# A new order of the steps in a fused cross-attention and feed-forward kernel

### Which function is being tuned?

```
x = x + xattn0(layernorm(x), ctx)   # 16 heads of 64, 77 keys, relative positions:
      attn  = hq.hk + skew(hq.head_r) + hk.ub + skew(head_r.vb);  /sqrt(128); mask; softmax
      out   = (attn @ hv) * sigmoid(q @ head_w);  out @ Wo + q;  layernorm * g + b
x = x + ffn0(layernorm(x))          # rounded activations and ternary weights:
      down(silu(gate(x)) * up(x)), inner width 512
x = x + xattn1(layernorm(x), ctx)   # gelu(x @ ctx.T) @ ctx
x = x + moe(layernorm(x))           # t + sum over 8 experts of w_e * (silu(t@ew1_e+eb1_e)@ew2_e+eb2_e),
                                    # weights: softmax over the top 2 of router logits
```

### What does the change do?

Only the list of steps differs. The steps are the same, the instructions of each are the same, and only their order on the engines changes; waits follow from the steps. Here is the part around the first score tile and the part around the last, cut from the two lists.

```diff
@@ first part @@
-hb0 ha0 bd0 bd1 hb1 bd2 bd3 ha1 bd4 bd5 ha2 hb2 bd6 ms0 bd7 bd8 bd9 hb3 bd10 ha3 bd11 bd12 qw0 ha4 bd13 bd14 rd0 hb4 bd15 ha5 bd16 hb5 c0 rd1 bd17 mx0 bd18 bd19 ex0 rd2 ha6 bd20 bd21 hb6 c1 bd22 mx1 rd3 bd23 bd24 vi0 vi1 ha7 ex1 bd25 nm0 hb7 bd26 c2 bd27 nm1 pt0 bd28 mx2 bd29 hb8 ha8 bd30 rd4 bd31 hb9 ex2 c3 ha9 nm2 pu0 mx3 pt1 pu1
+hb0 ha0 bd0 bd1 bd2 hb1 ha1 bd3 ms0 bd4 hb2 bd5 ha2 bd6 bd7 bd8 ha3 bd9 hb3 bd10 bd11 hb4 bd12 bd13 ha4 bd14 rd0 bd15 bd16 rd1 hb5 ha5 bd17 bd18 qw0 rd2 bd19 hb6 bd20 rd3 c0 vi0 vi1 ha6 bd21 mx0 ex0 bd22 bd23 c1 mx1 bd24 nm0 ex1 c2 bd25 hb7 bd26 pt0 pu0 mx2 bd27 ha7 nm1 ex2 c3 pt1 mx3 hb8 nm2 ha8 ex3 bd28 pv0 pu1
...
@@ around the last score tile @@
-c13 ft2 fs1 rd14 pu9 fd2 ft3 pt10 mx13 rd15 fd3 fn1 gs0 ex13 c14 mx14 gx0 c15 gn0 mx15 fi1 pu10 sp0 pv9 ex14 ex15 gh0 nm11 pv10 nm12 go0 fx1 rs0 nm13 pt11 fq1 pu11 fg4 pv11 vi3 rx0 fg5 rn0 pt12 pu12 nm14 rh0 ya2 fh4 m0.0
+c13 fd1 ft2 yn1 rd15 fh3 pt10 fs1 fd2 ex12 mx13 ft3 fn1 nm11 ex13 pv9 c14 fd3 pu10 gs0 pt11 fi1 mx14 pu11 pv10 xb2 fx1 gx0 c15 mx15 nm12 nm13 fq1 ex14 gn0 sp0 ex15 gh0 pv11 vi3 pt12 ya2 nm14 pu12 go0 fg4 rs0 pt13 pu13 yx2 pv12 yn2 fh4 fg5 ft4 pv13 fs2 rx0 fh5 fg6 rn0 pt14 fd4 pu14 nm15 ft5 fg7 fn2 pv14 fh6 rh0 m0.0
...
```

More of the change, by code:

```diff
@@ L68 @@
 ORDER = """
-hb0 ha0 bd0 bd1 hb1 bd2 bd3 ha1 bd4 bd5 ha2 hb2 bd6 ms0 bd7 bd8 bd9 hb3 bd10 ha3 bd11 bd12 qw0 ha4 bd13 bd14 rd0 hb4 bd15 ha5 bd16 hb5 c0 rd1 bd17 mx0 bd18 bd19 ex0 rd2 ha6 bd20 bd21 hb6 c1 bd22 mx1 rd3 bd23 bd24 vi0 vi1 ha7 ex1 bd25 nm0 hb7 bd26 c2 bd27 nm1 pt0 bd28 mx2 bd29 hb8 ha8 bd30 rd4 bd31 hb9 ex2 c3 ha9 nm2 pu0 mx3 pt1 pu1 bd32 bd33 pv0 rd5 ex3 pt2 pv1 bd34 bd35 pu2 nm3 hb10 bd36 bd37 pv2 c4 ha10 rd6 mx4 bd38 bd39 pt3 hb11 ex4 bd40 rd7 bd41 c5 mx5 ha11 pu3 nm4 bd42 bd43 pv3 ex5 c6 bd44 pt4 bd45 xb0 ha12 ya0 pu4 hb12 nm5 mx6 yx0 bd46 rd8 bd47 c7 ex6 mx7 hb13 ha13 yn0 bd48 nm6 rd9 bd49 pv4 bd50 bd51 bd52 pt5 hb14 bd53 fs0 fn0 c8 mx8 rd10 ha14 bd54 fi0 ex7 bd55 hb15 ex8 c9 bd56 ha15 pu5 rd11 mx9 nm7 bd57 pt6 fx0 nm8 ex9 pv5 bd58 bd59 c10 bd60 mx10 bd61 bd62 nm9 pu6 bd63 ex10 fq0 c11 nm10 fg0 rd12 pt7 pv6 mx11 pu7 fh0 fg1 pt8 rd13 ft0 pv7 vi2 pu8 ya1 fg2 fh1 pt9 fd0 ft1 yx1 xb1 c12 yn1 fd1 mx12 fg3 ex11 fh2 fh3 pv8 ex12 c13 ft2 fs1 rd14 pu9 fd2 ft3 pt10 mx13 rd15 fd3 fn1 gs0 ex13 c14 mx14 gx0 c15 gn0 mx15 fi1 pu10 sp0 pv9 ex14 ex15 gh0 nm11 pv10 nm12 go0 fx1 rs0 nm13 pt11 fq1 pu11 fg4 pv11 vi3 rx0 fg5 rn0 pt12 pu12 nm14 rh0 ya2 fh4 m0.0 pt13 rl0 ft4 fh5 pv12 pu13 m0.1 pt14 rw0 nm15 fd4 xb2 m0.2 fg6 pu14 ft5 rb0 m0.3 yx2 n0.0 fg7 m0.4 pv13 yn2 fh6 sp1 fh7 fs2 m0.5 ft6 n0.1 pt15 m0.6 fd5 ft7 fn2 pu15 fd6 m0.7 fd7 fi2 fx2 gs1 n0.2 xb3 pv14 m0.8 fq2 m0.9 fg8 pv15 gx1 fg9 m0.10 gn1 fh8 m0.11 gh1 n0.3 fh9 m0.12 ya3 ft8 go1 rs1 fg10 fd8 yx3 m0.13 ft9 fh10 n0.4 m0.14 fd9 yn3 ft10 fs3 rx1 n0.5 fg11 m0.15 rn1 fn3 n0.6 fd10 fi3 rh1 m1.0 fh11 n0.7 fx3 ft11 rl1 m1.1 m1.2 fq3 fd11 m1.3 m1.4 rw1 m1.5 gs2 fg12 m1.6 rb1 gx2 n1.0 n1.1 fh12 gn2 m1.7 fg13 m1.8 gh2 m1.9 n1.2 go2 ft12 fh13 m1.10 rs2 fg14 n1.3 ft13 m1.11 rx2 fg15 fd12 n1.4 fh14 m1.12 rn2 n1.5 m1.13 rh2 m1.14 m1.15 fd13 fh15 ft14 rl2 n1.6 m2.0 m2.1 fd14 m2.2 m2.3 ft15 m2.4 m2.5 rw2 fd15 gs3 m2.6 m2.7 n1.7 gx3 rb2 m2.8 m2.9 n2.0 gn3 n2.1 m2.10 gh3 n2.2 m2.11 go3 m2.12 rs3 n2.3 m2.13 rx3 n2.4 m2.14 n2.5 rn3 m2.15 n2.6 rh3 m3.0 m3.1 rl3 m3.2 n2.7 m3.3 m3.4 m3.5 m3.6 rw3 m3.7 m3.8 rb3 m3.9 n3.0 m3.10 n3.1 m3.11 m3.12 n3.2 m3.13 n3.3 m3.14 m3.15 n3.4 n3.5 n3.6 n3.7
@@ new lines @@
+hb0 ha0 bd0 bd1 bd2 hb1 ha1 bd3 ms0 bd4 hb2 bd5 ha2 bd6 bd7 bd8 ha3 bd9 hb3 bd10 bd11 hb4 bd12 bd13 ha4 bd14 rd0 bd15 bd16 rd1 hb5 ha5 bd17 bd18 qw0 rd2 bd19 hb6 bd20 rd3 c0 vi0 vi1 ha6 bd21 mx0 ex0 bd22 bd23 c1 mx1 bd24 nm0 ex1 c2 bd25 hb7 bd26 pt0 pu0 mx2 bd27 ha7 nm1 ex2 c3 pt1 mx3 hb8 nm2 ha8 ex3 bd28 pv0 pu1 bd29 bd30 pt2 bd31 pv1 rd4 pu2 bd32 nm3 bd33 rd5 hb9 bd34 ha9 bd35 pv2 pt3 pu3 bd36 bd37 hb10 rd6 c4 ha10 bd38 bd39 mx4 pv3 rd7 ex4 c5 ya0 bd40 xb0 bd41 nm4 hb11 bd42 ha11 bd43 mx5 bd44 yx0 bd45 c6 ex5 bd46 nm5 rd8 ha12 pt4 hb12 yn0 mx6 bd47 c7 bd48 rd9 pu4 bd49 pt5 hb13 mx7 fs0 ha13 bd50 ex6 bd51 rd10 ha14 bd52 pu5 hb14 nm6 fn0 bd53 ex7 c8 fi0 bd54 mx8 pv4 bd55 fx0 bd56 rd11 c9 bd57 mx9 nm7 bd58 ha15 ex8 hb15 ex9 bd59 c10 bd60 mx10 nm8 bd61 nm9 pt6 bd62 bd63 pu6 ex10 pv5 fq0 c11 nm10 fg0 rd12 pt7 pv6 pu7 fh0 mx11 fg1 pt8 ft0 pv7 vi2 pu8 ya1 fg2 rd13 fh1 pt9 fh2 xb1 fd0 rd14 ft1 c12 mx12 fg3 pv8 yx1 pu9 ex11 c13 fd1 ft2 yn1 rd15 fh3 pt10 fs1 fd2 ex12 mx13 ft3 fn1 nm11 ex13 pv9 c14 fd3 pu10 gs0 pt11 fi1 mx14 pu11 pv10 xb2 fx1 gx0 c15 mx15 nm12 nm13 fq1 ex14 gn0 sp0 ex15 gh0 pv11 vi3 pt12 ya2 nm14 pu12 go0 fg4 rs0 pt13 pu13 yx2 pv12 yn2 fh4 fg5 ft4 pv13 fs2 rx0 fh5 fg6 rn0 pt14 fd4 pu14 nm15 ft5 fg7 fn2 pv14 fh6 rh0 m0.0 pt15 fi2 m0.1 fd5 pu15 ft6 fx2 xb3 rl0 m0.2 pv15 fq2 fh7 m0.3 rw0 fd6 ya3 fg8 m0.4 rb0 ft7 n0.0 yx3 fg9 m0.5 fh8 sp1 fd7 gs1 m0.6 ft8 n0.1 fh9 m0.7 fg10 ft9 m0.8 n0.2 gx1 yn3 fh10 fd8 m0.9 gn1 fs3 fg11 fd9 m0.10 gh1 m0.11 n0.3 ft10 fh11 go1 m0.12 rs1 n0.4 fn3 fi3 ft11 fd10 m0.13 n0.5 fd11 fx3 m0.14 gs2 rx1 n0.6 fq3 m0.15 rn1 n0.7 gx2 rh1 m1.0 m1.1 rl1 m1.2 m1.3 gn2 m1.4 m1.5 rw1 m1.6 m1.7 fg12 rb1 gh2 m1.8 n1.0 fg13 fh12 n1.1 m1.9 m1.10 n1.2 fh13 go2 rs2 m1.11 m1.12 ft12 fg14 m1.13 ft13 fd12 fh14 rx2 n1.3 n1.4 fg15 m1.14 fd13 rn2 n1.5 rh2 m1.15 fh15 m2.0 rl2 ft14 n1.6 m2.1 m2.2 fd14 ft15 m2.3 m2.4 rw2 m2.5 fd15 m2.6 m2.7 gs3 n1.7 m2.8 gx3 m2.9 rb2 n2.0 gn3 m2.10 m2.11 gh3 n2.1 m2.12 go3 rs3 n2.2 m2.13 m2.14 n2.3 rx3 n2.4 m2.15 rn3 n2.5 n2.6 m3.0 rh3 m3.1 m3.2 rl3 m3.3 n2.7 m3.4 m3.5 m3.6 m3.7 rw3 m3.8 m3.9 rb3 m3.10 m3.11 n3.0 m3.12 m3.13 n3.1 m3.14 m3.15 n3.2 n3.3 n3.4 n3.5 n3.6 n3.7
```

### What did one profiled run look like?

The page is one execution under the profiler, slowest core; times in us unless marked ns, Lnnn a source line. Parts: engine busy times, 40 slices in busy tenths (PEclk is TensorE's granted clock), DMA queues, the critical chain, the costliest instruction groups (busy, mean ns, idle before and its releaser), DMA issues.

```text
span 392.7 us, 8373 instructions
## 1 busy us (share of the span) xinstructions
PE 363.8 (93%) x3018; PEld 273.2 (70%) x3018; DVE 247.7 (63%) x742; ACT 250.6 (64%) x511; POOL 140.1 (36%) x138
## 2 busy tenths in 40 slices
PE   8989789699999999998998489999999999999996
PEld 7687345345685656576664478987788878898795
DVE  1498425347534876998999578764886675454334
ACT  1445476157755486777884688869987886475540
POOL 0082000116442568266667664731641130112000
PEclk9999999799999999999999879999999999999999
DMA  7905365999896749779944100000000000000000
GB/s 256 396 16 162 110 240 191 199 228 258 234 242 158 184 122 264 186 185 218 195 109 150 63 3 1 2 0 2 1 28 3 0 3 0 28 3 0 29 0 27
DMA packets 57707, 44.10 MB, mean 112 GB/s; under 512 B 36180, under 2 KB 46812, under 8 KB 57411
## 3 DMA queue, kind: packets, MB, share of 16 engines
q1 hardware_dynamic: 50968, 38.98, 38.2%
q10 hardware_dynamic: 6699, 4.60, 3.8%
HBM read 21.65 MB, written 21.92 MB: 111 GB/s over the span
## 4 chain that ended last, share of the span: by engine, by line
PE 76%; DVE 8%; ACT 6%; DMA 3%; issue 3%; POOL 2%; ACTq 2%; SPq 0%; DVEq 0%; POOLq 0%
PE ps L1170 13%; PE ps L984 9%; PE ps L1010 8%; PE ps L1048 7%; PE ps L1153 4%; PE ps L1032 4%; PE ps L963 4%; PE ps L1155 4%; PE ps L968 3%; PE ps L1154 3%; PE ps L923 2%; PE ps L1012 2%; DMA RP<-in_ew 2%; PE ps L1074 2%; DVE RS L762 1%
## 5 line engine op out<-in xcount | busy, mean ns | idle before, releaser
L432 POOL TENSOR_TENSOR RS<-RS,mx 128x1232 f32<-128x1232 f32 x16 | 36.0, 2249 | 82.3 <-DVE mx L768 82.3
L1170 PEld LDWEIGHTS ps<-RE,RP 128*128 128x128 f32 x512 | 60.7, 192 | 2.7 <-issue 1.0
L1170 PE MATMUL ps<-RE,RP 128*128 128x128 f32 x512 | 62.0, 276 | 0.0
L668 ACT ACTIVATE RP<-ps,RL 128x512 f32<-128x512 f32 x64 | 43.9, 687 | 22.6 <-PE ps L1155 22.2
L889 DVE SCALAR_TENSOR_TENSOR x<-ps,RL,x 128x128 f32<-128x128 f32 x128 | 35.9, 343 | 30.9 <-PE ps L1170 29.9
L1010 PE MATMUL ps<-keysA,qT 128*128 128x512 f32 (+1 forms) x96 | 43.7, 536 | 3.9 <-DVE RS L762 3.7
L984 PEld LDWEIGHTS ps<-RP 64*64 64x64 f32 x1024 | 30.5, 136 | 23.7 <-issue 18.2
L984 PE MATMUL ps<-RP 64*64 64x140 f32 x1024 | 41.7, 295 | 3.0 <-ACT RP L503 1.6
L436 POOL TENSOR_TENSOR RS<-RS,fac 128x1232 f32<-128x1232 f32 x16 | 36.0, 2250 | 22.5 <-DVE fac L778 22.0
L762 DVE TENSOR_TENSOR RS<-ps,RS 128x512 f32<-128x512 f32 (+1 forms) x48 | 26.8, 582 | 22.3 <-PE ps L1012 16.6
L1048 PE MATMUL ps<-outV,RT 128*128 128x128 f32 (+1 forms) x320 | 39.1, 277 | 1.5 <-DVE y L786 1.2
(11 more groups left out here) (152 smaller groups left out, 697.0 us busy)
## 6 DMA issues: line engine op xcount, KB each, us to landing
skew_scratch<-RP SPq DMA_DIRECT2D x64, 280.0 KB, 2.9
RS<-skew_scratch SPq DMA_DIRECT2D x32, 308.0 KB, 5.5
vo_scratch<-RW ACTq DMA_DIRECT2D x1, 2464.0 KB
outV<-vo_scratch SPq DMA_DIRECT2D x4, 576.0 KB, 6.3
x<-in_x SPq DMA_DIRECT2D x4, 256.0 KB, 9.1
RE<-in_ew SPq DMA_DIRECT2D x1, 1024.0 KB, 4.9
RP<-in_ew SPq DMA_DIRECT2D x1, 1024.0 KB, 7.0
out<-x SPq DMA_DIRECT2D x4, 256.0 KB, 2.3
```

The lines of the kernel that those rows point to most:

```text
L432: nc.gpsimd.tensor_tensor(s_heads(t), s_heads(t), wide(mx, t), ALU.subtract).then_inc(sm_sub, 1)
L668: nc.scalar.activation(ehT[:, k, :], ps[:, e1_bank(g, k), :], ACT.Silu, bias=eb1[:, k:k + 1]).then_inc(eh_done, 1)
L1170: last = nc.tensor.matmul(ps[:, e2_bank(g, e), D * k:D * k + D], ehT[:, 2 * e + i, P * k:P * k + P], ew2[:, 2 * e + i, :], start=(i == 0), ...
```

### What were the times without the change?

| | |
|---|---|
| time, median of 3 runs | 396.41 us (394.71 to 396.65) |
| the profiled execution | 394.71 us, span 392.7 us |
| TensorE matmul busy | 363.8 us (93%) |
| VectorE, ScalarE, GpSimd busy | 247.7 (63%), 250.6 (64%), 140.1 us (36%) |
| DMA | 44.10 MB, mean 112 GB/s |
| chain that ended last | TensorE 76%, VectorE 8%, ScalarE 6%, DMA 3% |
| band matmuls (`bd`, L984) | 41.7 us busy, 1024 passes |
| score matmuls (`c`, L1010) | 43.7 us busy, 96 passes |

### What was expected?

TensorE, busy 363.8 of 392.7 us, was taken as the bound, so only its idle time and low clock could change. 396.4 - 5.2 (wait and clock at tile 0) + 1 (close reads) = 392.2 us, range 387.5 to 397.5.

### Faster or slower?

Slower: a run takes 0.81% more time than it did.

The changed kernel takes 398.74 us, median of 20 executions (396.71 to 400.98), against 396.34 us for the kernel before (393.9 to 396.86, 20 executions). The ratio is 1.0081, 95% interval 1.0058 to 1.0104: slower by 0.8%, where 392.2 us and a gain were forecast. The profiled execution took 398.56 us, with a span of 396.8 us.

A forecast was written before the change was run, and what follows sets the result against it.

The forecast's parts named there:

- 3.2 us wait: Tile 0 of the attention: TensorE stands still inside c0 for the skewed scores; moved work was to remove all 3.2 us.
- 2 us of low clock: Behind the wait in c0, until 80 us: TensorE at clock 0.50 to 0.53, costing some 2 us, to be removed.
- the gain of 5.2 us: At tile 0: 3.2 us of waiting and 2 us of low clock removed, before 1 us allowed for close reads.
- two places: Tile 0 of the attention, 5.2 us to gain, and the 4.9 us before go0, given nothing.
- the stall for the ew1 load: Before go0: 4.9 us waiting on a load issued after c15; expected to stay with its low clock, given no gain.
- The way to the other side: First softmaxes start some 4 us later, the wait only moves, go0 stall grows; about 399 us, slower chance 0.17.
- crowded reads: At the first tiles: four score reads follow closely, 1 us allowed; in the slower case they hold up seven band buffers.

### Why was the prediction wrong?

**The main cause.** The new order costs time behind the first tiles, in two parts that I had not looked at, and at the first tiles it only moved the wait that it was to remove. With the new order only between pv0 and c11 the kernel took 399.26 us against 394.44 (ratio 1.0097, 1.3 us of it at a seam); with the new order only behind c15 it took 397.32 against 394.70 (1.0058); with the new order only up to pv0 it took 393.88 against 394.70 (0.9975, interval to 1.0001). The parts don't add up exactly, as each has a seam where the two lists meet. TensorE does the same 364 us of work, but waits 27.7 instead of 24.1 us and changes between tile shapes more often.

The clock hides a part of it. If (1 - mean granted clock) x span is taken off each execution, the kernel before is left with 388.2 us (55 executions, the same in three series within 0.2 us), the changed kernel with 392.9, the new order up to pv0 alone with 390.0, and the one in the middle alone and the one behind c15 alone with 391.5 each. This is an estimate, and it takes off somewhat too much: executions of the kernel before at 0.978 and 0.991 differ by 4.4 us, where it gives 5.1. By it the new order costs some 4.7 us at the full clock, and some of that, up to 1.8 us, at the first tiles.

**What was forecast for c0.** The forecast said that four band units and a projection moved ahead of the first score step would remove its 3.2 us wait and 2 us of low clock. This is the step that failed. The wait for the scores did go, but TensorE then waited for VectorE, which works its steps in the order of the list. The changed kernel's chain, around c0 and inside c2 (start us, us, what):

```profile
73.79 0.97 DVE wqf L745
74.76 0.14 issue
74.89 1.10 PE ps L1010 x2
...
84.43 0.04 DVE mx L768
84.46 1.32 issue
85.78 0.44 DVE RP L754
86.22 1.35 DVE sm L773
...
88.14 0.69 DVE RS L762
88.83 0.04 issue
88.88 0.65 PE ps L1010 x2
```

1.45 us pass before c0, for the quantisation that now stands right ahead of it; 0.53 us before a band unit; and 1.93 us inside c2, whose sum stands behind a maximum, a band copy and a row sum. That is 3.9 us of waits for the 3.2 removed. Moving the quantisation back changed which step waits, and not the time (399.54 us, the changed kernel 398.74). So of the gain of 5.2 us only the part from the clock could come, and with the new order up to pv0 alone the kernel gained 0.8 us in the median.

**The clock.** I took the 2 us of low clock as something that each execution pays. They are paid in some. Five profiled kernels have the old order around c0 and a stall of 2.9 to 3.3 us there; behind it the clock was low in three and full in two. These are the stretches behind that stall, one with full clock (the old order with a new tail) and one with low clock (the new order in the middle only):

```profile
75.50:79.00 3.50, 2.73 (x52) 2.04 (x53) 2.78 (x5) 1.28 (x5) 0.72 (x1) 1.00 1.31 194
```

```profile
73.60:80.00 6.40, 6.11 (x57) 3.70 (x57) 2.86 (x5) 2.72 (x7) 2.25 (x1) 0.54 0.87 176
```

From bd0 to pv0 the same work took 58.4 us in the first case and 60.5 us in the second: 2.1 us, as I had sized it. But the mean granted clock over 21 executions of the changed kernel is 0.9847, hardly above the 0.9831 of the kernel before (55 executions in all series). Of spans of 396.8 and 392.8 us that is 6.1 against 6.6 us lost to the clock, 0.5 us saved and not 2. It is a mean over the whole program and doesn't say where the clock was low. With the new order up to pv0 alone the mean was 0.989, and 2.3 us were saved, as forecast; with the whole new order most of that is lost again at other places, and why is open. The Trainium skill's page "TensorE: Matmul & The Clock Gate", in the section on the clock gate, says that the gate's window runs freely and that the same kernel can meet it differently from run to run. The mean clocks of the kernel before, from 0.978 to 0.991 in its executions, agree.

**The rest of the list.** The forecast priced two places and gave the rest nothing, though the whole list is new. In the middle, two things can be read. First, TensorE changes more often between the 64x64 tiles of the band units and the full array: 23 unbroken runs from pv0 on instead of 17, at about 0.2 us each, 1.2 us. Joining them again, with nothing else changed, gave 1.1 us in the trace and a ratio of 1.0052 instead of 1.0081. The Trainium skill's page "TensorEngine Tiling (Array Packing)", section "Key Properties", says that a change of tiling mode drains TensorE. The timeline fits that, with 0.64 us for a unit alone against 1.11 us for two; the drain itself stands in no row. Second, the first transposes of the feed-forward block (L1059) need the last band units copied out of PSUM. VectorE's timeline of the changed kernel at that place (start us, us, operation):

```profile
174.75 1.43 DVE L773 TENSOR_REDUCE sm<-RS 128x16 f32<-128x1232 f32 x1
...
177.11 1.42 DVE L773 TENSOR_REDUCE sm<-RS 128x16 f32<-128x1232 f32 x1
178.57 0.25 DVE L774 RECIPROCAL sm<-sm 128x16 f32<-128x16 f32 x1
178.86 0.69 DVE L778 SCALAR_TENSOR_TENSOR fac<-hw,sm 128x16 f32<-128x16 f32 x1
179.47 0.44 DVE L754 COPY RP<-ps 128x280 f32<-128x280 f32 x1
```

and of the kernel before:

```profile
175.00 1.42 DVE L768 TENSOR_REDUCE mx<-RS 128x16 f32<-128x1232 f32 x1
176.34 0.44 DVE L754 COPY RP<-ps 128x280 f32<-128x280 f32 x1
176.70 1.42 DVE L773 TENSOR_REDUCE sm<-RS 128x16 f32<-128x1232 f32 x1
```

The new list lets two softmax sums go ahead of the last copy (L754, 0.44 us), and TensorE waits 1.82 us; in the old one the copy goes ahead of the sum, and the wait is 0.81 us. The two, 1.2 and 1.0 us, come to about the 2.1 us that the traces show between pv0 and c11. The first was tried by joining the runs; the second is read from the two traces, and no run moved the copy alone.

**The tail.** The forecast left the stall for the ew1 load and the low clock behind it as they were, and by themselves they did stay: 4.9 us before, 4.4 us after, clock 0.50 to 0.51 behind both. What it missed is the slack around them. c15 comes 8.8 us later (216 against 208 us) and the last values come earlier (pv15 at 256 against 267 us), so the softmax between them, which had 59 us, has 40. With the load taken out of the way in both orders, the old one took 391.25 and the new one 395.40 us, and the waits before the transposes of the probabilities were 1.7 and 5.2 us, 1.3 and 3.3 us of them behind c15. With the new order only behind c15 these waits were 6.6 us and the stall for the load was gone. So the order of the tail is shown to cost time, 2.3 us by the ratio of that run; that the lack of slack is the reason is argued from the traces, and in part other waits of the old tail offset it. Which step of the tail costs how much was not tried.

**The way to the other side** that the forecast named was half right: the wait at the first tiles did only move. But it moved to VectorE's steps, and crowded reads holding up the band buffers were not seen: no wait of TensorE of over 0.2 us in the changed kernel is put down to DMA, and ScalarE and VectorE wait for DMA only once, for the ew1 load. Nor did the stall before go0 grow by 2 or 3 us; it was 4.4 us after 4.9. The number of that sentence, 399 us, was near by luck.

### What carries over to other kernels?

When a whole issue order is replaced, price all of it: for each engine compare how long the queue ahead of each operation that the bound engine waits for is, not only the biggest waits of the old trace. By the traces here, a short copy that frees the bound engine belongs ahead of long reductions on its own engine, and a chain through three engines wants its ends far apart in the order; no run tried either alone. A low clock behind a stall is worth its price times the share of executions in which it occurs.

### What did the hardware show?

- A change between 64x64 tiles and the full array costs TensorE time. Two units together take 1.11 us and one alone 0.64 us. A projection takes 0.86 us between full-array steps, 0.96 us with band units on one side and 1.06 us between two runs of them. Six runs of band units fewer gave back 1.1 us, 0.2 us each.
- The same stall of about 3 us, in the same order of instructions, was followed by a low clock in three profiled executions and by full clock in two; the difference is 2.1 us between two of them. Behind the stall of 4.2 to 4.9 us for the load the clock was low in all seven profiled executions that have it.
- The clock can also be low where nothing was changed. At 25 to 30 us it was 0.66 to 0.74 in four of the eleven profiled executions, the changed kernel's among them, and bd0 started at 48.0 to 48.5 us; in the other seven it was 1.00, and bd0 started at 46.3 to 46.6 us.
